# Routing sums and products on GpSimd, the norms' 1e-6 on ScalarE, the late logits in two pieces

**Profiler page.** How to read it: one execution, slowest core, us unless ns; L and a number is a source line. 1 busy time by engine, 2 the same in 40 slices (tenths; PEclk the granted TensorE clock), 3 DMA queues, 4 the chain that set the end, 5 groups by cost and what they waited for, 6 DMA issues and landing times.

```text
span 860.4 us, 9704 instructions
## 1 busy us (share of the span) xinstructions
PE 742.8 (86%) x3328; PEld 483.6 (56%) x3328; DVE 532.6 (62%) x824; ACT 385.4 (45%) x665; POOL 404.5 (47%) x333
## 2 busy tenths in 40 slices
PE   3997998889998777799799975769977999996998
PEld 1653454444554434578689844448764556563565
DVE  7459989999999999239544557863784010105342
ACT  1523534344552423478635328545425555553331
POOL 1116497557997989835512361331043423346200
PEclk9989999999999999999979857886989999998999
DMA  8000002004000102995340041000000000000001
GB/s 314 1 0 1 0 2 98 1 1 157 17 19 10 64 13 57 186 185 162 111 149 2 1 152 26 1 0 1 1 1 1 0 1 1 1 1 1 24 24 49
DMA packets 31997, 39.45 MB, mean 46 GB/s; under 512 B 19208, under 2 KB 25224, under 8 KB 31504
## 3 DMA queue, kind: packets, MB, share of 16 engines
q1 hardware_dynamic: 29456, 34.63, 14.7%
q0 software_dynamic: 2496, 4.24, 1.6%
HBM read 30.92 MB, written 11.91 MB: 50 GB/s over the span
## 4 chain that ended last, share of the span: by engine, by line
PE 49%; DVE 35%; issue 7%; POOL 3%; SPq 2%; DMA 2%; ACT 2%; DVEq 0%; ACTq 0%; POOLq 0%; PEldq 0%
DVE ps L548 6%; DVE tK L555 6%; DVE tK L541 5%; PE ps L1383 4%; PE state L1254 4%; PE ps L1185 3%; PE ps L1599 3%; PE state L1583 3%; PE state L1577 3%; PE state L1590 3%; PE state L1642 3%; DVE pred L589 2%; PE ps L1633 2%; PE state L1332 2%; PE state L1631 2%
## 5 line engine op out<-in xcount | busy, mean ns | idle before, releaser
L1725 POOL TENSOR_TENSOR tI<-tJ,tDE 128x512 f32<-128x512 f32 x128 | 161.3, 1293 | 69.6 <-ACT tJ L909 69.1
L1254 PE MATMUL state<-tK,fx 128*128 128x512 f32 x256 | 134.0, 648 | 39.4 <-DVE tK L555 39.0
L909 ACT ACTIVATE tJ<-state 128x1024 f32<-128x1024 f32 x64 | 65.4, 1023 | 125.2 <-DVE tK L541 122.1
L1254 PEld LDWEIGHTS state<-tK,fx 128*128 128x128 f32 x256 | 48.2, 202 | 106.4 <-DVE tK L555 64.3
L1185 PE MATMUL ps<-tC,wt 128*128 128x512 f32 x192 | 94.4, 612 | 1.2 <-ACT tC L879 0.8
L541 DVE TENSOR_TENSOR tK<-state,tFG 128x1024 f32<-128x1024 f32 x62 | 75.2, 1213 | 13.1 <-PE state L1254 12.6
L548 DVE TENSOR_REDUCE ps<-tK 128x128 f32<-128x1024 f32 x64 | 78.3, 1224 | 1.1
L555 DVE TENSOR_TENSOR tK<-tFG,ps 128x1024 f32<-128x1024 f32 x64 | 77.7, 1215 | 1.1
L1805 POOL TENSOR_TENSOR tK<-tJ 128x512 f32<-128x512 f32 x28 | 34.6, 1268 | 80.0 <-PE ps L1599 65.8
L1268 PEld LDWEIGHTS ps<-fx,tI 128*128 128x128 f32 x512 | 57.8, 141 | 18.9 <-issue 16.4
L1268 PE MATMUL ps<-fx,tI 128*128 128x128 f32 x512 | 61.2, 273 | 2.0 <-ACT tFG L914 2.0
(11 more groups left out here) (270 smaller groups left out, 1496.9 us busy)
## 6 DMA issues: line engine op xcount, KB each, us to landing
tBH<-experts SPq DMA_DIRECT2D x12, 514.5 KB, 5.4
tDE<-experts SPq DMA_DIRECT2D x11, 514.5 KB, 5.3
xs<-blank SPq DMA_DIRECT2D x1, 2990.0 KB, 16.1
tBH<-xs SPq DMA_DIRECT2D x1, 2080.0 KB, 9.5
tA<-x SPq DMA_DIRECT2D x4, 512.0 KB, 6.7
tA<-x SPq DMA_DIRECT2D x1, 2048.0 KB, 7.7
tBH<-y SPq DMA_DIRECT2D x1, 2048.0 KB, 7.6
out<-tA SPq DMA_DIRECT2D x8, 256.0 KB, 2.1
```

The lines of the kernel that those rows point to most:

```text
L909: a.activation(copies[t % 2][:, hf * HALF:(hf + 1) * HALF], state[:, hf * HALF:(hf + 1) * HALF], ACT.Copy).then_inc(s(f"state_copied{hf}"), 1)
L1254: last = t_.matmul(state[:, c:c + SC], lhsT=F["nident"], rhs=outer[:, c:c + SC], start=False, stop=True, skip_group_check=True)
L1725: last = g.tensor_tensor(out, half(copies[t % 2], hf)[:, :, n * HD:(n + 1) * HD, :], q.unsqueeze(2).broadcast_to([P, H // 2, HD, HD]), ALU ...
```

**Old kernel.**

| what | value |
|---|---|
| time, median of 3 runs | 856.06 us (853.72 to 860.81) |
| time of the profiled execution | 862.27 us |
| span of its profile | 860.4 us |
| PE busy | 742.8 us (86%) |
| DVE busy | 532.6 us (62%) |
| POOL busy | 404.5 us (47%) |
| ACT busy | 385.4 us (45%) |
| chain that ended last | PE 49%, DVE 35%, issue 7%, POOL 3% |
| mean granted clock | 0.924 |

**Reference program.**

```python
k = _short_conv(x @ Wk.T + bk, wk_conv, bk_conv)      # q and v likewise
beta = jax.nn.sigmoid(x @ Wbeta.T + bbeta)
knorm = jnp.linalg.norm(k, axis=-1, keepdims=True)
qnorm = jnp.linalg.norm(q, axis=-1, keepdims=True)
k = k / (knorm + EPS)                                  # EPS = 1e-06
v = v / (knorm + EPS)
q = q / (qnorm + EPS)
def step(S, inp):                                      # one token
    q_t, k_t, v_t, b_t = inp
    pred = jnp.einsum('bhk,bhkv->bhv', k_t, S)
    S = S + b_t[..., None, None] * (k_t[..., None] * (v_t - pred)[..., None, :])
    o_t = jnp.einsum('bhk,bhkv->bhv', q_t, S)
    return (S, o_t)
...
router_logits = xt @ Wr + br
gates = jnp.max(jax.nn.softmax(router_logits, axis=-1), axis=-1, keepdims=True)
idx = jnp.argmax(router_probs, axis=-1)
onehot = jax.nn.one_hot(idx, E, dtype=xt.dtype)
h = jax.nn.relu(jnp.einsum('te,td,edf->tf', onehot, xn, W1) + b1[idx])
y = jnp.einsum('te,tf,efd->td', onehot, h, W2) + b2[idx]
y = y * gates
```

**Change tried.** Three things are changed, and their waits with them. Adding 1e-6 to the norms is an ACT instruction after the square root, where it was a DVE one before the reciprocal. Most sums and products of the routing are GpSimd's, spread over tokens 3, 6, 9, 11 and 12; DVE keeps the maxima, the comparisons and the two scans, and its work sits at tokens 3, 5, 8, 9, 11 and 14. The logits of tokens 12 to 31, computed by TensorE in one piece in token 0, come in two pieces of ten in token 1, and DVE takes them in token 2. ScalarE's Sigmoid moves from token 2 to 4, its Exp from 4 to 5. Some semaphores are merged.

```diff
 EARLY_LOGITS = 12
+LATE_LOGITS = {(1, 0): (EARLY_LOGITS, 22), (1, 1): (22, T)}
...
             def route(t):
 
-                if t == 1:
-                    take_logits(1)
-                elif t == 2:
+                if t == 3:
                     dve.wait_ge(s("logits_in"), 2)
-                    link(v.tensor_reduce(top, lg, AX.X, ALU.max))
-                    v.tensor_tensor(m3[1], lg, over_e(top), ALU.subtract).then_inc(s("shifted"), 1)
-                    link(v.tensor_tensor(m3[0], lg, over_e(top), ALU.is_equal))
-                elif t == 3:
-                    link(v.tensor_tensor(m3[0], m3[0], desc, ALU.mult))
+                    link(v.tensor_reduce(top, router, AX.X, ALU.max))
+                    v.tensor_tensor(m3[0], router, over_e(top), ALU.is_equal).then_inc(s("route_dve"), 1)
+                elif t == 5:
+                    dve.wait_ge(s("std_ready"), 3)
+                    v.reciprocal(rstd2, rstd2).then_inc(s("rstd2_ready"), 1)
+                    dve.wait_ge(s("route_pool"), 1)
                     link(v.tensor_reduce(top, m3[0], AX.X, ALU.max))
                     v.tensor_tensor(by_expert(onehot).rearrange("p e t -> p t e"), m3[0], over_e(top),
                                     ALU.is_equal).then_inc(s("onehot_ready"), 1)
-                    dve.wait_ge(s("onehot_ready"), 1)
-                elif t == 5:
-                    dve.wait_ge(s("std_ready"), 3)
-                    v.reciprocal(rstd2, rstd2).then_inc(s("rstd2_ready"), 1)
-                elif t == 6:
-                    dve.wait_ge(s("exp_ready"), 1)
-                    link(v.tensor_reduce(top, m3[1], AX.X, ALU.add))
-                elif t == 7:
+                elif t == 8:
+                    dve.wait_ge(s("route_pool"), 2)
                     dve.wait_ge(s("rows_ready"), 1)
                     v.reciprocal(rows3[:, :, P + 1], top).then_inc(s("gate_set"), 1)
-                elif t == 8:
                     dve.wait_ge(s("ranked"), 1)
                     v.tensor_copy(ranks_sb, ps[6][:, 0:2 * T * E0]).then_inc(s("ranks_in"), 1)
                     dve.wait_ge(s("ranks_in"), 1)
                     dve.wait_ge(s("route_in"), 16)
                 elif t == 9:
-                    link(v.tensor_tensor_scan(upto, G["reset"], before_t, 0.0, ALU.mult, ALU.add))
-                    link(v.tensor_scalar(count, by_expert(upto)[:, :, T - 1], 0.5 * (ET - 1), 1.0 / ET, ALU.add, ALU.mult))
-                    link(v.tensor_scalar(count, count, 12582912.0, None, ALU.add))
-                    link(v.tensor_scalar(count, count, 12582912.0, None, ALU.subtract))
-                elif t == 10:
-                    link(v.tensor_tensor_scan(ends, G["reset"][:, 1:1 + E0], count, 0.0, ALU.mult, ALU.add))
-                    link(v.tensor_tensor(base, ends, count, ALU.subtract))
-                    link(v.tensor_scalar(base, base, float(ET), None, ALU.mult))
-                    link(v.tensor_tensor(place, upto, before_t, ALU.subtract))
+                    v.tensor_tensor_scan(upto, G["reset"], before_t, 0.0, ALU.mult, ALU.add).then_inc(s("route_dve"), 1)
                 elif t == 11:
-                    link(v.tensor_tensor(place, place, before_p, ALU.add))
-                    link(v.tensor_tensor(by_expert(place), by_expert(place),
-                                         base.unsqueeze(2).broadcast_to([P, E0, T]), ALU.add))
-                elif t == 12:
-                    link(v.tensor_tensor(place, place, onehot, ALU.mult))
-                    link(v.tensor_reduce(top, by_expert(place).rearrange("p e t -> p t e"), AX.X, ALU.add))
-                elif t == 13:
-                    v.tensor_copy(slot[:], top).then_inc(s("slots_ready"), 1)
+                    dve.wait_ge(s("route_pool"), 3)
+                    v.tensor_tensor_scan(ends, G["reset"][:, 1:1 + E0], count, 0.0, ALU.mult, ALU.add).then_inc(s("route_dve"), 1)
+                    dve.wait_ge(s("route_dve"), 3)
+                elif t == 14:
+                    dve.wait_ge(s("slots_ready"), 1)
                     link(v.tensor_tensor(passed, ends.unsqueeze(1).broadcast_to([P, NT, E0]),
                                          G["tiles"].unsqueeze(2).broadcast_to([P, NT, E0]), ALU.is_le))
-                elif t == 14:
                     link(v.tensor_reduce(number, passed, AX.X, ALU.add))
                     link(v.tensor_scalar(number, number, float(E0 - 1), None, ALU.min))
                     v.tensor_copy(expert[:], number).then_inc(s("experts_known"), 1)
@@ -519,7 +500,6 @@
 
             def norm_scales(g):
                 dve.wait_ge(s("norms_ready"), g + 1)
-                link(v.tensor_scalar(norms[:], norms[:], 1e-6, None, ALU.add))
                 v.reciprocal(norms[:], norms[:]).then_inc(s("scales_ready"), 1)
...
                 by_key(t, LO)
                 if t >= 1:
                     spread_miss(t - 1, HI)
+                if t == 2:
+                    take_logits(1)
                 predict(t, LO)
                 spread_miss(t, LO)
...
@@ -872,7 +854,8 @@
 
             def norm_roots(g):
                 act.wait_ge(s("norms_summed"), g + 1)
-                a.activation(norms[:], norms[:], ACT.Sqrt).then_inc(s("norms_ready"), 1)
+                link(a.activation(norms[:], norms[:], ACT.Sqrt))
+                a.activation(norms[:], norms[:], ACT.Identity, bias=eps6).then_inc(s("norms_ready"), 1)
 
...
                     take_qkv(g, 1)
-                if t == 2:
+                if t == 4:
                     act.wait_ge(s("logits_in"), 2)
                     a.activation(bt[:, EARLY_LOGITS:T, 0:H], bt[:, EARLY_LOGITS:T, 0:H],
                                  ACT.Sigmoid).then_inc(s("beta_ready"), 1)
-                elif t == 4:
+                elif t == 5:
                     act.wait_ge(s("shifted"), 1)
                     a.activation(gates[:, T * E0:2 * T * E0], gates[:, T * E0:2 * T * E0],
                                  ACT.Exp).then_inc(s("exp_ready"), 1)
...
-            def logits(t0, t1, bank):
+            def logits(t0, t1, bank, base, done):
                 for t in range(t0, t1):
-                    last = t_.matmul(bank[:, (t - t0) * (H + E0):(t - t0 + 1) * (H + E0)],
+                    last = t_.matmul(bank[:, (t - base) * (H + E0):(t - base + 1) * (H + E0)],
                                      lhsT=xnT0[:, t * P:(t + 1) * P], rhs=W["wbrT"], start=True, stop=True)
-                last.then_inc(s("logits_done"), 1)
+                if done:
+                    last.then_inc(s("logits_done"), 1)
 
...
-                if t == 0 and part == 1:
+                if (t, part) in LATE_LOGITS:
                     pe.wait_ge(s("qkv_in"), 6)
-                    logits(EARLY_LOGITS, T, ps[7])
+                    first, past = LATE_LOGITS[t, part]
+                    logits(first, past, ps[7], EARLY_LOGITS, past == T)
                 elif t == 7 and part == 1:
                     rank_tokens()
...
+            def over_experts(out, x, work, op):
+
+                link(g.tensor_tensor(work[:, :, 0:4], x[:, :, 0:4], x[:, :, 4:8], op))
+                link(g.tensor_tensor(work[:, :, 0:2], work[:, :, 0:2], work[:, :, 2:4], op))
+                return g.tensor_tensor(out, work[:, :, 0], work[:, :, 1], op)
+
+            def route(t):
+
+                if t == 3:
+                    pool.wait_ge(s("route_dve"), 1)
+                    g.tensor_tensor(m3[1], router, over_e(top), ALU.subtract).then_inc(s("shifted"), 1)
+                    g.tensor_tensor(m3[0], m3[0], desc, ALU.mult).then_inc(s("route_pool"), 1)
+                elif t == 6:
+                    pool.wait_ge(s("exp_ready"), 1)
+                    pool.wait_ge(s("onehot_ready"), 1)
+                    over_experts(top, m3[1], m3[3], ALU.add).then_inc(s("route_pool"), 1)
+                elif t == 9:
+                    pool.wait_ge(s("route_dve"), 2)
+                    link(g.tensor_scalar(count, by_expert(upto)[:, :, T - 1], 0.5 * (ET - 1), 1.0 / ET, ALU.add, ALU.mult))
+                    link(g.tensor_scalar(count, count, 12582912.0, None, ALU.add))
+                    g.tensor_scalar(count, count, 12582912.0, None, ALU.subtract).then_inc(s("route_pool"), 1)
+                    link(g.tensor_tensor(place, upto, before_t, ALU.subtract))
+                    link(g.tensor_tensor(place, place, before_p, ALU.add))
+                elif t == 11:
+                    pool.wait_ge(s("route_dve"), 3)
+                    link(g.tensor_tensor(base, ends, count, ALU.subtract))
+                    link(g.tensor_scalar(base, base, float(ET), None, ALU.mult))
+                    link(g.tensor_tensor(by_expert(place), by_expert(place),
+                                         base.unsqueeze(2).broadcast_to([P, E0, T]), ALU.add))
+                elif t == 12:
+                    pool.wait_ge(s("gate_set"), 1)
+                    link(g.tensor_tensor(place, place, onehot, ALU.mult))
```

(40 more changed lines are left out.)

**Outcome.** The edit saved 3.0% of the run time.

| | before | after |
|---|---|---|
| time, median | 858.27 us (853.72 to 860.81, 4 runs) | 833.09 us (831.94 to 835.09, 4 runs) |
| profiled execution: its own time, and its span | 862.27, 860.4 us | 833.82, 832.0 us |
| PE busy, DVE busy | 742.8, 532.6 us | 735.2, 529.0 us |
| POOL busy, ACT busy | 404.5, 385.4 us | 410.8, 389.1 us |

The ratio after to before is 0.9699, 95% interval 0.9658 to 0.974: 3.0% faster, about 26 us. No engine's busy time moves by more than 8 us, and DVE's by only 3.6: over the whole span DVE seems hardly relieved.

The account below looks back on a forecast made before the run. VectorE was taken to set the scan's pace, with GpSimd close behind. The terms 9.5 + 11.5 + 3 + 2 - 1.5 - 3 = 21.5 us came off 856, giving 835 us, range 827 to 847.

Parts of the forecast that it names:

- VectorE sets the pace: In the scan, waits from 216 to 335 us run mainly through VectorE's three 1024-wide operations; a bare step takes about 7.6 us.
- Norms: The eight VectorE additions of 1e-6 sum to about 12 us; moving them takes some 9.5 us off the chain.
- Routing: Operations leaving VectorE at tokens 2, 3 and 9 to 13 give 11.5 us; GpSimd's full stretch costs 1 to 2.
- Logits: The 5.0 us burst held the next state back; splitting it gains net 3 us, part returning in token 1.
- The clock: VectorE's long operations left TensorE idle and at half clock; fewer of them give perhaps 2 us back.
- GpSimd as the second limit: GpSimd is close behind VectorE, with little slack for routing in tokens 9 to 12; 3 us taken off.
- The other side: GpSimd's strided routing costs twice the price, exchanges stall tokens 6, 9, 11, 12; time ends at 860 us; slower given 0.03.

**Why the prediction was right, and where a step missed.**

- **The outcome.** Forecast were 835 us (827 to 847) and faster by over 1%; measured 833.09 us, ratio 0.9699. The main cause is that the scan over 32 tokens runs at VectorE's pace, and the change takes from VectorE short sums and products between SBUF operands, most of whose time was spent held behind GpSimd. The direct proof, for the norms: with the addition of 1e-6 kept on VectorE and merely written to PSUM instead of SBUF, its eight executions fell from 11.9 to 2.3 us, the two of 3.37 us to 0.28, and the kernel from 859.4 to 848.92 us (ratio 0.9873, 0.9834 to 0.9912). For the routing the hold is read from the timelines: 256-wide operations took 1.26 to 1.38 us under GpSimd's products and 0.43 us beside an idle GpSimd. The three parts by themselves: routing on GpSimd 0.9888 (0.9821 to 0.9955), the 1e-6 on ScalarE 0.9927 (0.99 to 0.9955), the logits in two pieces 0.9947 (0.9921 to 0.9974).
- **The closeness of 835 to 833.09 is partly luck.** The sum forecast 21.5 us off 856; measured were about 26 us off 858.27. Within the sum the norms were put too high, and the 3 us set against GpSimd came at another place than said.
- **VectorE sets the pace, so what leaves it shortens the step: right.** From token 0 to token 31 the changed kernel gained 28 us on the one before; from the start of the chain over chunks to the end both took 480 to 481 us.
- **Norms, 9.5 us for the additions of 1e-6 leaving VectorE: right in kind, too high in size, and the partner wrong.** With the additions on ScalarE alone the kernel gained 6 us (4 to 9 by the interval), in PSUM 11 (8 to 14). The intervals meet, so which is better is open. Part of the price did not vanish: with the addition in PSUM, the 256-element scan behind it at token 9 took 1.57 us instead of 0.79, and a cast and a comparison at token 13 took 1.06 and 1.28 instead of 0.28 and 0.34. The prediction put the two additions of 3.37 us down to GpSimd's scatters. The timeline shows other partners: four products in a row, the addition of 296.71 us ending at 300.08 and the fourth product at 299.99.
- **What the hold is.** The Trainium skill says, in SBUF — State Buffer, section Who interferes with whom, that VectorE's `tensor_scalar` in a two-port mode contends with GpSimd for a shared port pair, that a VectorE instruction with two SBUF inputs contends with a GpSimd instruction that reads SBUF, and that whoever comes second is blocked for the whole of the other's instruction. The traces agree: 1.31 us under products against 0.43 us beside an idle GpSimd for 256-wide two-input instructions, and 0.28 us for the addition once its output is in PSUM. Here the wait could last over several GpSimd instructions in a row: 3.37 us against 1.29 for a single product. In which mode the additions ran no trace shows.
- **Routing, 11.5 us off VectorE less 1.5 in GpSimd's full stretch: right within the noise.** Alone it gave about 10 us (4 to 15 by the interval), by the difference of the kernel without it and the change 12.6. GpSimd does a 256-wide operation in 0.61 to 0.73 us, as priced (0.7). In the full stretch, tokens 4 to 7, the lead fell from 8.2 to 7.5 us.
- **Logits, 3 us: right within the noise, with the clock left out of the account.** Alone they gave 4.6 us (2 to 7 by the interval). VectorE's wait of 7.98 us for the state behind the logits was not the burst alone: behind the burst of forty 24-column matmuls the granted clock was 0.56 for 6.8 us, and two updates that take 3.8 us at full clock took 6.6; with pieces of twenty it stayed at 1.00. The late update and late take that were foreseen came (waits of 1.20 and 1.95 us).
- **The clock, 2 us back as VectorE's long instructions go: borne out by reading only.** The step behind the first addition of 3.37 us had TensorE idle for 3.25 us and then slow (four matmuls in 3.61 us instead of 1.9 to 2.0); in the changed kernel it is 1.6 us shorter. No run tried the clock by itself.
- **GpSimd as the second limit, 3 us taken off for its work at tokens 9 to 12: a loss of that size came, but elsewhere and for another reason.** From token 9 to 13 the lead grew from 9.6 to 17.9 us; from token 14 to 17 it fell from 19.6 to 17.0. There it was, by the timeline, not GpSimd's own work that ran out of time, but VectorE's remaining short instructions that were held by it (a scalar operation of 23 columns took 1.09 us instead of 0.18), and a slow stretch of TensorE behind them, with four matmuls in 3.26 us instead of 1.9 to 2.0. At token 11, too, a scan of eight elements took 2.52 us instead of 0.16 and ended 0.04 us after four products did. With the busy and issue time of GpSimd at some 97% of the stretch from 180 to 320 us (128.65 us busy of 140, and about 7 of issue gaps), it is nevertheless next in line.
- **The other side, a scan bound by GpSimd at 860 us, did not come.** The routing operations were not slower there than priced, and the exchanges at tokens 3, 6, 9, 11 and 12 cost no long wait.

**What to carry to other kernels.**

Look at the shortest instructions of the engine on the critical path: where one takes several times what its width asks and ends with a neighbour's instruction, it is waiting. Before moving such an instruction to another engine, try writing it to PSUM; here that was two lines, the instructions of 3.37 us fell to 0.28, and the kernel was 11 us faster (8 to 14 by the interval), of which the one trace taken shows 7 in the scan. Then look at the SBUF instruction behind it, which may take the wait over. And a busy time summed over the span says little of relief: here VectorE's fell by 3.6 us while the kernel gained 26.

**What was not expected of the hardware.**

- A VectorE instruction can be held over many GpSimd instructions that follow each other without a gap: 3.37 us over parts of four products, 2.52 us for a scan of eight elements, 16.87 us for a 128x128 scaling beside the last 8.0 us of twelve products and one sum of 8.83 us. In other places an addition of the norms got in between two products (1.06 us, at 225.38 us in the kernel before). What decides this was not tried. Reciprocals were not held at all: 0.94 to 0.96 us whatever ran beside them.
- Forty matmuls of 24 columns in one burst, with TensorE busy throughout, were followed by the lower clock (0.53 to 0.56 in the windows behind) in both kernels whose windows were read, and the matmuls of the next update show it in all four kernels with the single burst: the second pair took 1.91 us, where it took 1.02 in the three kernels with two pieces of twenty and an update between them. The two kinds differ in the length of the bursts and in their place. The second layer of the kernel before shows the like: behind thirty-two matmuls of 8 columns (578.32 us, 3.63 us long) four 512-wide ones took 2.89 us, and the next thirty-two of 8 columns 6.84.
- Moving work off VectorE seems to give the clock back in places: the step from token 22 to 23 took 9.48 us before and 7.86 after, and TensorE's slow stretch explains these 1.6 us, since the held addition lies in the step before. Behind that addition TensorE sat idle for 3.25 us, and its next four 512-wide matmuls took 3.61 us instead of 1.9 to 2.0. At tokens 14 and 15 of the kernel after a slow stretch is new. Which of them recur from run to run was not followed.
